# A fused transformer block: the first tile's k laid out by ScalarE, the last tile's second Hadamard stage on TensorE, and a new order of the work

**Profiler page.** One profiled execution on the slowest core, in us unless ns is written; L12 is line 12 of the kernel. 1 busy time (PEld: TensorE's weight loads), 2 busy tenths in 40 slices (PEclk: granted clock), 3 DMA queues, 4 the chain that ended last, 5 costly groups with the idle time before them and its releaser, 6 DMA issues.

```text
span 164.3 us, 4474 instructions
## 1 busy us (share of the span) xinstructions
PE 149.4 (91%) x1464; PEld 109.5 (67%) x1474; DVE 132.1 (80%) x356; ACT 128.2 (78%) x284; POOL 122.4 (74%) x212
## 2 busy tenths in 40 slices
PE   7686584698999999999999999999999999999993
PEld 7543352576665566667655879465779787889992
DVE  0799999669999695688699649987866899999982
ACT  3329998889999999989987981498978687976460
POOL 8628977978999999845356886976555699798950
PEclk9959999569999999999999999999999999999999
DMA  5999983233124241110000000000000001001014
GB/s 171 392 361 408 399 260 68 55 106 82 42 47 86 53 109 30 52 34 4 2 0 0 4 0 0 2 4 0 0 4 4 0 0 34 2 0 38 0 55 137
DMA packets 13782, 12.51 MB, mean 76 GB/s; under 512 B 5568, under 2 KB 12736, under 8 KB 13632
## 3 DMA queue, kind: packets, MB, share of 16 engines
q1 hardware_dynamic: 13472, 11.45, 22.0%
q10 hardware_dynamic: 288, 0.79, 1.3%
HBM read 9.15 MB, written 2.16 MB: 69 GB/s over the span
## 4 chain that ended last, share of the span: by engine, by line
PE 75%; DMA 9%; DVE 6%; ACT 5%; SPq 2%; issue 1%; DVEq 0%; ACTq 0%
PE banks L1178 33%; PE banks L1163 11%; PE banks L1340 9%; DMA v_scratch<-vs 6%; PE banks L1172 4%; PE banks L1355 4%; DMA context_tables<-in_context 4%; PE banks L1156 2%; PE banks L1320 2%; PE banks L1194 2%; PE banks L1251 2%; PE banks L1269 2%; ACT qkx L961 1%; PE banks L1206 1%; SPq L685 1%
## 5 line engine op out<-in xcount | busy, mean ns | idle before, releaser
L1178 PE MATMUL banks<-up_tables,hT 128*128 128x512 f32 x64 | 30.7, 600 | 0.0
L1340 PE MATMUL banks<-had_tables,uT 128*128 128x128 f32 x128 | 16.7, 276 | 0.0
L1340 PEld LDWEIGHTS banks<-had_tables,uT 128*128 128x128 f32 x128 | 15.7, 192 | 1.3 <-DVE uT L1570 0.8
L1178 PEld LDWEIGHTS banks<-up_tables,hT 128*128 128x128 f32 x64 | 10.9, 190 | 8.3 <-issue 7.9
L848 POOL TENSOR_SCALAR sc<-sc,wscale 128x1 f32<-128x1 f32 x40 | 10.8, 277 | 5.5 <-DVE sc L1438 2.9
L1099 ACT ACTIVATE gu<-banks,sc 128x512 f32<-128x512 f32 x16 | 11.1, 693 | 2.5 <-PE banks L1178 2.4
L982 ACT ACTIVATE qT<-banks 128x512 bf16<-128x512 int16 x15 | 8.7, 595 | 5.1 <-PE banks L1172 4.9
L869 POOL TENSOR_TENSOR gu<-gu,upc 128x512 f32<-128x512 f32 x8 | 10.2, 1275 | 2.4 <-ACT upc L1107 2.4
L886 POOL TENSOR_TENSOR staging<-staging 128x512 f32<-128x512 f32 x7 | 8.9, 1270 | 2.3 <-DVE staging L1570 1.6
L1156 PE MATMUL banks<-ones 128*128 128x128 f32 x60 | 9.6, 323 | 1.0 <-POOL ones L767 1.0
L1156 PEld LDWEIGHTS banks<-ones 128*128 128x128 f32 x60 | 8.9, 234 | 1.0 <-POOL ones L767 1.0
(11 more groups left out here) (179 smaller groups left out, 495.5 us busy)
## 6 DMA issues: line engine op xcount, KB each, us to landing
v_scratch<-vs SPq DMA_DIRECT2D x8, 136.0 KB, 2.4
vd<-v_scratch SPq DMA_DIRECT2D x32, 34.0 KB, 2.0
up_tables<-in_up SPq DMA_DIRECT2D x1, 1025.0 KB, 9.7
uT<-in_gate_w SPq DMA_DIRECT2D x1, 1024.0 KB, 11.3
gu<-in_upper_w SPq DMA_DIRECT2D x1, 1024.0 KB, 13.4
staging<-in_down_w SPq DMA_DIRECT2D x1, 1024.0 KB, 9.6
out<-xs SPq DMA_DIRECT2D x8, 128.0 KB, 1.8
kd<-qkT SPq DMA_DIRECT2D x28, 32.0 KB, 1.8
```

What stands on the lines that cost most here:

```text
L1178: last = m(out, left[:, c, :], right[:, c, :], start=(c == 0), stop=(c == chunks - 1))
L1340: last = m(out[:, c * P:(c + 1) * P], uT[:, t % R, chunk, :], had, start=True, stop=True)
```

**Starting point.**

- median of 3 runs: 165.96 us (165.53 to 168.02)
- the profiled execution's own time: 166.11 us
- its span: 164.3 us, 4474 instructions
- PE busy: 149.4 us (91%)
- weight loads (PEld): 109.5 us (67%)
- DVE, ACT, GpSimd busy: 132.1 (80%), 128.2 (78%), 122.4 us (74%)
- chain that ended last: PE 75%, DMA 9%, DVE 6%, ACT 5%

**Task.**

```python
x = x + attn(layernorm(x))    # RMSNorm, ternary qkv (activations in 8 bits), rope, softmax in blocks
                              # of 32 tokens, 16 heads of 16, ternary o; RMSNorm, up 256->1024 in f32,
                              # silu(gate)*value, ternary down 512->256
x = x + mix(layernorm(x))     # teacher_logits @ softmax(query @ key^T)^T
x = x + ffn(layernorm(x))     # each h_bitlinear(x, w) = act_quant(fwht(x)) @ weight_quant(w).T
                              # down(silu(gate(x)) * up(x)), 256 -> 1024 -> 256

def fwht(x):                  # normalised Walsh-Hadamard transform of the last axis
    h = 1
    while h < n:
        x = x.reshape(-1, n // (2 * h), 2, h)
        a, b = x[:, :, 0, :], x[:, :, 1, :]
        x = jnp.stack([a + b, a - b], axis=2).reshape(-1, n)
        h *= 2
    return x / np.sqrt(n)
```

**Modification.** For tile 0, ACT copies q from PSUM and writes k straight from PSUM into `kd` with four copies scaled by the table of ones and zeros; DVE's `mask_k` is gone. For tile 7, the two Hadamard products take in the next butterfly: each output chunk is a sum of two products, the second with a negated table (a fourth table in the input) where a difference is wanted. The butterfly that is left is done by GpSimd on the first half, from ACT's copy, and by DVE on the second, with one operand copied by ACT and one from PSUM. The fillers are fewer and elsewhere. All rank numbers are new, and with them the order of the work on each engine and the banks.

```diff
-    "mask_k": ("dve", 1.8, ["qk_turned"], []),
...
-FILLERS = {("turn_q_1", 5): 5, ("ffn_down2", 5): 4, ("turn_q_0", 6): 2, ("turn_q_1", 7): 5}
+FILLERS = {("turn_q_0", 7): 3, ("ffn_down2", 7): 2}
...
-TILE_RANK = [0, -30.75, 85.75, 67.25, -36.75, 71.25, 85.75, 54.75]
-WEIGHT_RANK = [-4.5, 289.5, 5.5, 405, 133.5, 270]
+TILE_RANK = [0, -55.5, 86.5, 80, -14.25, 77.5, 74.25, 101.75]
+WEIGHT_RANK = [-9, 256.5, -13, 547, 318.5, 346]
...
@@ GpSimd, butterfly
                 if t == TILES - 1:
-                    pool.wait_ge(last_half_summed, 1)
+                    pool.wait_ge(*ended("half_copied", t))
+                    pool.wait_ge(done["turn_z"], FF // H)
+                    values = hc[:, t % R, :]
                 else:
                     pool.wait_ge(*ended("half_paired", t))
...
+                    values = ha[:, t % R, :]
+                pairs = values.rearrange("p (g two w) -> p two g w", two=2, w=P)
+                out = rotated(t)[:, 0:values.shape[1]].rearrange("p (g two w) -> p two g w", two=2, w=P)
                 g.tensor_tensor(out[:, 0], pairs[:, 0], pairs[:, 1], ALU.add).then_inc(done["butterfly"], 1)
                 g.tensor_tensor(out[:, 1], pairs[:, 0], pairs[:, 1], ALU.subtract).then_inc(done["butterfly"], 1)
@@ ACT
+            def first_qk_turned():
+                act.wait_ge(done["turn_qk"], 1)
+                src = place("turn_qk", 0).rearrange("p (c m) -> p c m", m=P)
+                a.copy(qkT[:, 0, 0:2, :], src[:, 0:2, :])
+                for h in range(NH // 4):
+                    last = a.activation(kd[:, 0, :, h, :], src[:, 2:4, :], ACT.Copy, scale=own_head[:, h:h + 1])
+                last.then_inc(free_of("turn_qk", 0)[0], 1)
...
+            def last_copied(_):
+                t = TILES - 1
+                act.wait_ge(done["hadamard_1"], t + 1)
+                pairs = place("hadamard_1", t).rearrange("p (g two w) -> p two g w", two=2, w=P)
+                a.copy(uc[:, t % R, 0:2 * P].rearrange("p (g w) -> p g w", w=P), pairs[:, 0]).then_inc(last_copied_done, 1)
@@ PE, hadamard
+                if t == TILES - 1:
+                    for c, chunk in enumerate((0, 1, 4, 5)):
+                        cols = out[:, c * P:(c + 1) * P]
+                        m(cols, uT[:, t % R, chunk, :], had, start=True, stop=False)
+                        last = m(cols, uT[:, t % R, chunk + 2, :], minus_had if n else had, start=False, stop=True)
+                    last.then_inc(done[f"hadamard_{n}"], 1)
+                    return
@@ DVE
-            def mask_k(_):
-                dve.wait_ge(*ended("qk_turned", 0))
-                for h in range(NH // 4):
-                    v.tensor_scalar(kd[:, 0, :, h, :], qkT[:, 0, 2:4, :], own_head[:, h:h + 1], None,
-                                    ALU.mult).then_inc(done["mask_k"], 1)
...
+            def last_half_rotated(t):
+                dve.wait_ge(last_copied_done, 1)
                 dve.wait_ge(done["turn_z"], FF // H)
-                copy, product = hc[:, t % R, :], place("hadamard_1", t)
-                v.tensor_tensor(ha[:, t % R, 0:FF // 2], copy, product, ALU.add).then_inc(last_half_summed, 1)
-                read("hadamard_1", t, v.tensor_tensor(ha[:, t % R, FF // 2:], copy, product, ALU.subtract))
-                pairs = ha[:, t % R, FF // 2:].rearrange("p (g two w) -> p two g w", two=2, w=P)
+                first = uc[:, t % R, 0:2 * P].rearrange("p (g w) -> p g w", w=P)
+                second = place("hadamard_1", t).rearrange("p (g two w) -> p two g w", two=2, w=P)[:, 1]
                 out = rotated(t)[:, FF // 2:].rearrange("p (g two w) -> p two g w", two=2, w=P)
-                v.tensor_tensor(out[:, 0], pairs[:, 0], pairs[:, 1], ALU.add).then_inc(dve_step, 1)
-                v.tensor_tensor(out[:, 1], pairs[:, 0], pairs[:, 1], ALU.subtract).then_inc(dve_step, 1)
+                v.tensor_tensor(out[:, 0], first, second, ALU.add)
+                read("hadamard_1", t, v.tensor_tensor(out[:, 1], first, second, ALU.subtract))
```

More of the change, by code:

```diff
@@ L145 @@
                "weigh1": [("loaded", "first")], "turn_z": [("loaded", "first")], "rope": [("loaded", "rope")],
-               "scores": [("loaded", "mask"), ("mask_k", 0)], "spread_v": [("clear", 0)], "rotate": [("loaded", "had")],
+               "scores": [("loaded", "mask")], "spread_v": [("clear", 0)], "rotate": [("loaded", "had")],
                "half_paired": [("weight_out", 4)]}
 WARM_UP = 14
-FILLERS = {("turn_q_1", 5): 5, ("ffn_down2", 5): 4, ("turn_q_0", 6): 2, ("turn_q_1", 7): 5}
+FILLERS = {("turn_q_0", 7): 3, ("ffn_down2", 7): 2}
 BANKS = 8
@@ new lines @@
+TILE_RANK = [0, -55.5, 86.5, 80, -14.25, 77.5, 74.25, 101.75]
+WEIGHT_RANK = [-9, 256.5, -13, 547, 318.5, 346]
+CONTEXT_RANK = -3.5
+ENERGY_RANK = [-5.5, -1.5, 2, -6.5, 15, -6.5, -6, 0]
+URGENT = {"stats1": 141, "weigh1": -9, "centre1": 19, "quant_z": 4, "turn_z": -32, "z_turned": 8,
+          "project_qkv": 14, "rope": 13, "v_out": -12, "rope_add": -25, "v_write": -10, "spread_v": -9,
+          "turn_qk": 31.5, "qk_turned": 8, "spread_k": -23.5, "scores": -12, "shift": 12, "exp": 18.5,
+          "turn_p": -0.5, "p_turned": -2, "apply_p": 17, "context": -7, "quant_c": 28.5, "scale_c": -2.5,
+          "turn_c": -10, "c_turned": 3, "add_o": 4, "square": -10.5, "rstd2": -6, "turn_h": -1,
+          "h_turned": -24.5, "ffn_gate": 220.5, "ffn_value": 171.5, "gated": 6.5, "quant_a": -11,
+          "scale_a": 18.5, "turn_a": 43, "ffn_down": -14.5, "square3": -8, "rstd3": -6.5, "turn_xln": -38.5,
+          "xln_turned": 9.5, "mix": -4, "add_mix": -1, "turn_x3": 29, "x3_copied": 7, "x3_paired": -44.5,
+          "rotate": 29, "square4": 3, "rstd4": -4, "largest_f": 20.5, "quant_f": 26.5, "scale_f": -17.5,
+          "turn_f": 9, "gate_0": -3, "up_0": 381, "gate_1": -0.5, "silu2_0": 50, "gated2_0": -13,
+          "gated2_1": -23.5, "turn_u_0": 3.5, "turn_u_1": 44.5, "u_copied": -7, "u_paired": 7,
+          "hadamard_1": 3.5, "half_copied": 23, "half_paired": 7, "butterfly": -7.5, "largest_q": -5,
+          "quant_q_0": -4.5, "scale_q": 6, "turn_q_0": -19, "turn_q_1": -0.5, "q_turned_0": 18.5,
+          "ffn_down2": 606, "add_out": -3.5, "store": 18, "norm1": -3, "rstd1": -1, "scale1": 101.5}
@@ new lines @@
+FOLD_RANK = -4
+SINGLE_RANK = {("stats1", 0): 1, ("stats1", 1): -36, ("stats1", 3): 15.5, ("stats1", 4): -1, ("stats1", 5): 3,
[5 rows of a table added]
+               ("quant_z", 2): 15, ("quant_z", 3): 107.5, ("quant_z", 5): 72.5, ("quant_z", 6): -34.5,
+               ("quant_z", 7): -16.5, ("turn_z", 2): -120.5, ("turn_z", 3): -8, ("turn_z", 4): -62,
+               ("turn_z", 5): 90.5, ("turn_z", 6): 3, ("turn_z", 7): -0.5, ("z_turned", 0): 43,
+               ("z_turned", 1): 52, ("z_turned", 2): -10.5, ("z_turned", 3): -1, ("z_turned", 4): 25.5,
+               ("z_turned", 5): -131.5, ("z_turned", 6): -7.5, ("z_turned", 7): -7.5,
+               ("project_qkv", 0): -22.5, ("project_qkv", 1): -16, ("project_qkv", 3): 4,
+               ("project_qkv", 4): -62.5, ("project_qkv", 5): -1, ("project_qkv", 6): 113.5,
+               ("project_qkv", 7): 258.5, ("rope", 0): 91, ("rope", 2): 50, ("rope", 3): 31.5,
+               ("rope", 4): 1.5, ("rope", 5): 1, ("rope", 7): 5.5, ("v_out", 0): -0.5, ("v_out", 1): -21,
+               ("v_out", 3): -1, ("v_out", 4): 47, ("v_out", 5): 156.5, ("v_out", 6): -38, ("v_out", 7): 108.5,
+               ("rope_add", 0): -264.5, ("rope_add", 1): 27.5, ("rope_add", 3): -41, ("rope_add", 4): 6,
+               ("rope_add", 5): 1.5, ("rope_add", 6): 36, ("rope_add", 7): 46.5, ("v_write", 0): -15,
+               ("v_write", 1): -15, ("v_write", 2): 26, ("v_write", 3): -46.5, ("v_write", 4): 21.5,
+               ("v_write", 6): 103.5, ("v_write", 7): 38, ("spread_v", 2): 5, ("spread_v", 3): 146,
+               ("spread_v", 4): 12, ("spread_v", 5): 8.5, ("spread_v", 6): 49.5, ("spread_v", 7): -58,
+               ("turn_qk", 0): -28.5, ("turn_qk", 1): 52, ("turn_qk", 3): 61, ("turn_qk", 4): -1,
+               ("turn_qk", 5): 14.5, ("turn_qk", 6): -17.5, ("turn_qk", 7): -27.5, ("qk_turned", 0): 42.5,
+               ("qk_turned", 1): -38.5, ("qk_turned", 2): 13, ("qk_turned", 3): -7, ("qk_turned", 4): -19,
+               ("qk_turned", 5): -61, ("qk_turned", 7): 24, ("spread_k", 0): -114, ("spread_k", 1): -4,
+               ("spread_k", 2): -3, ("spread_k", 3): 26.5, ("spread_k", 4): -5.5, ("spread_k", 5): -36,
+               ("spread_k", 7): -43, ("scores", 0): 11.5, ("scores", 1): 10.5, ("scores", 2): 6.5,
+               ("scores", 3): 87.5, ("scores", 4): 42, ("scores", 5): 102.5, ("shift", 0): 4, ("shift", 1): 14,
+               ("shift", 2): 12.5, ("shift", 3): 58, ("shift", 4): -15, ("shift", 5): -18.5, ("shift", 6): 50,
+               ("shift", 7): 14, ("exp", 0): -2, ("exp", 1): -42.5, ("exp", 3): -31, ("exp", 4): -146.5,
+               ("exp", 5): 34.5, ("exp", 6): -81.5, ("exp", 7): 5, ("turn_p", 0): -36, ("turn_p", 1): 19,
```

(132 more changed lines are left out.)

164 lines of the change are left out of this document (6 added, 158 removed), and 112 rows, old and new, of the table SINGLE_RANK.

**Estimate beforehand.** The prediction took PE (TensorE) to bound the kernel once the first scores run (30.3 us), with 75% of the chain. Terms: 166.0 - 0.3 (k) - 1.3 (tail) - 0.4 (new order) = 164.0 us, range 161.3 to 166.3.

**After the run.** About level: a run takes 0.4% less time than it did.

The changed kernel took 165.27 us (median of 22 executions, 164.74 to 167.87); the kernel before took 165.94 us in the same comparison. The ratio is 0.996, interval 0.9942 to 0.9978: faster by 0.67 us, 0.4%. The profiled execution took 164.95 us, with a span of 163.1 us. The ratios leave out the few executions in a slower state of the chip, which the medians include.

What follows compares the result with a forecast made beforehand.

Steps and rivals of the forecast that it cites:

- the terms for what lies ahead of the last tile: Front, ahead of tile 7: -0.3 us for k laid out by ScalarE and -0.4 us for the new order.
- The term for the tail: Last tile: z complete about 5.3 us after the first Hadamard product starts instead of 6.6, so -1.3 us on the chain.
- The room for the doubled products: PE in the tail: eleven fillers fewer free 2.6 us, paying for 1.9 us of products and leaving 0.7 us.
- The term for k: Front, tile 0's k layout: VectorE loses 1.71 us, ScalarE gains 1.2; later work pulled by a few tenths, -0.3 us.
- ScalarE's 1.2 us: Front: five 256-column evictions replace one of 512, adding 1.2 us on ScalarE, an engine nearly as full.
- The term for the new order: Front: the new order can win a little more in PE's idle time, -0.4 us.
- The strongest way to the slow side: Near 30 us ScalarE's longer copy idles PE 1.2 us more, doubled products fill PE: about 167.5 us; no separate chance.

**Why the prediction was right in direction and in its range, and wrong in size.**

**The measured cause.** The kernel went from 165.94 to 165.27 us because the last tile's path is shorter: from the start of its first Hadamard product to the end of the span it takes 13.4 us in place of 14.5. Nothing was won ahead of it: that product starts at 149.68 us against 149.77 before, though TensorE's mean granted clock in this execution was 0.979 against 0.969. With the last tile alone put back to the old form in the changed kernel, its path was 15.2 us and the time 168.34 us. The forecast was 164.0 us, a gain of 2.0 us, three times the measured 0.67. That 165.27 us lies in the range of 161.3 to 166.3 says little, as the range is 5 us wide.

**The steps that failed** are the terms for what lies ahead of the last tile, -0.3 us for laying out k on ScalarE and -0.4 for the new order, and adding them to the tail's -1.3 as if each stood alone. The last tile should have started about 0.7 us sooner; at equal clock it started later, by an estimated 0.4 us (worked out below).

**The term for the tail, -1.3 us: right for the path, but only in a fitted order.** The sum had 5.3 us from the first product to the last tile's complete rows in place of 6.6. The rows were complete after 5.2 us; VectorE then had an output of another tile to scale (0.48 us), so the row maximum started after 5.6 us in place of 6.8, 1.2 us less. What the step left out is that the neighbouring tiles share those engines. With the last tile's change alone in the old order the kernel took 168.07 us, 2.1 us slower. The doubled product kept PE from tile 4's transpose, GpSimd waited 1.65 us for it before tile 6's butterfly, and ScalarE began to quantise the last tile 1.6 us after its scale was ready. With that transpose and tile 6's maximum moved ahead, and 11 of 16 fillers gone, it took 166.36 us; with ScalarE quantising tiles 6 and 7 first and 3 more fillers gone, 165.59 us, against 165.78 of the kernel before in that comparison. The tail was then as short as in the changed kernel (13.3 us), and yet almost no gain was left: the last tile's first product started at 150.38 us, after PE had waited 0.40 us for GpSimd's quantisation, which the transpose moved ahead of it needs. So -1.3 us of path is not -1.3 us of time; part is paid by a later start.

**The room for the doubled products** was to come from 11 fillers fewer, 2.6 us against 1.9, and leave 0.7 us of PE. PE's busy time fell by 0.2 us (149.4 to 149.2). Taking out fillers alone was not run. In the old order with the last tile's change they were in the way: four records ahead of tile 6's transpose held PE from 158.16 to 158.61 us.

**The term for k, -0.3 us: wrong in sign in the old order.** It was argued that the scores of the first tile start 6 us after k is ready, so that this change touches nothing but VectorE's load. The cost is not on the way to those scores. It is what stands behind the copies in ScalarE's queue: with only this part of the change in the old kernel, the eviction of a later tile's z waited, PE waited 1.66 us for it and VectorE 1.83 us for PE, the last tile's first product started at 151.00 us, and the kernel took 167.31 us against 165.97 (0.9 us slower by the ratio of the comparison, 1.3 by the medians). The prediction had named ScalarE's 1.2 us as the danger, priced it at zero, and credited a few tenths for VectorE.

**The term for the new order, -0.4 us: not a term of its own.** With k put back on VectorE in the new order, at one place in its queue, the time was 167.45 us, 2.2 us more than the changed kernel; another place may cost less. Each of the two pieces tried alone in the old kernel made it slower, by 1.3 and 2.1 us, and each taken out of the new one made that slower, by 2.2 and 3.1 us. Such a run keeps an order that was made for other work, so these figures hold the misfit of the order as well as the worth of the piece. Against the best hand-made version of the old order (165.59 us with the last tile's change, these four moves and two fillers left) the changed kernel is ahead by 0.3 us, or 0.5 with each taken against the kernel before in its own comparison, and the intervals overlap (0.9961 to 1.0021, and 0.9942 to 0.9978). The new order without either piece was not run, so what it is worth by itself stays open.

**The strongest way to the slow side** was that ScalarE's longer copy leaves PE idle 1.2 us more near 30 us. As a mechanism it is real, seen with k alone (first product of the last tile 1.2 us later); in the changed kernel the scores came 3.7 us sooner all the same, and PE idles in 30 to 40 us instead (busy 6.41 us).

**The clock.** Part of the profiled pair's 1.2 us is the clock. In the comparison of the first experiments, executions of the kernel before with a mean granted clock near 0.98 took 165.81 us (16 of them) and those near 0.97 took 166.55 us (2). Near 0.98 the changed kernel took 165.10 us (12 of them), so at the same clock the change brings 0.7 us, the difference of the medians. The spans of these executions are 164.0 and 163.3 us in the median. Less tails of 14.5 and 13.4 us, the last tile would start near 149.5 us before and near 149.9 after: a tail shorter by 1.1 us and a start later by 0.4 make the 0.7. This is an estimate, as each tail is read from one profile. The losses of the pieces are smaller at equal clock, and stay. Near 0.98 the old kernel took 167.33 us with the last tile's change alone (5 executions) and 166.65 with k on ScalarE alone (2), against 165.81; the new one took 167.04 with k on VectorE (2), against 165.10. With the last tile undone it took 168.24 us near 0.97 (4), against 165.82 (8).

**What to carry to other kernels.**

In a kernel whose engines run fixed queues, cost a moved operation by what stands behind it in its new queue, not by its own consumer's slack: 1.3 us more on ScalarE cost about a microsecond though its result was needed 6 us later. When a stage of the last tile is shortened, list what the tiles beside it need from the same engines in that time, and move those first. Try the parts of a joint change apart and the order with each: gains that need each other must not be added. A piece taken out of a fitted order shows what it costs there, and no more.

**What the runs showed of the hardware that was not expected.**

- VectorE's sum of two SBUF operands (128x256, f32) took 0.94 us while GpSimd's butterfly on SBUF operands took 0.91 us beside it (the changed kernel with the last tile's old form). In the kernel before the same sum took 0.41 us and the butterfly 0.74, at different times; the sum had only a one-column GpSimd operation beside it, which took 0.69 us where that operation takes 0.28 on average. In the changed kernel VectorE's sum has one operand in PSUM and took 0.42 us with GpSimd's butterfly at 0.73 us beside it. The Trainium skill, SBUF — State Buffer, section "Who interferes with whom", says that a VectorE operation with two SBUF inputs contends with a GpSimd operation that reads SBUF, over a port pair that is locked exclusively; the 0.94 and the 0.69 us agree with waits of that kind, on either side, and so does the 0.42 us without one.

```profile
153.76 0.69 POOL L848 TENSOR_SCALAR sc<-sc,wscale 128x1 f32<-128x1 f32 x1
153.99 0.41 DVE L1607 TENSOR_TENSOR z<-staging 128x256 f32<-128x256 f32 x1
```

- TensorE's granted clock drops to half (1.2 GHz) in the front in stretches that differ between executions, after PE has been partly idle. In the kernel before PE was busy for 5.49 us of 20 to 30 us, and from 28.9 to about 35 us its clock was 0.50; it had another such stretch near 10 us. In the changed kernel the low stretches lie near 11 and 25 us. The time follows: the kernel before took 165.81 us at a mean of 0.98 (16 executions), 166.55 at 0.97 (2) and 166.89 at 0.96 (6). The Trainium skill, TensorE: Matmul & The Clock Gate, Part 1 (the HAM clock gate), says that the same kernel can meet the gate in another phase from run to run, which agrees with these different mean clocks of one kernel.
